# Router weights fetched with one 128-partition DMA per block in a mixture-of-experts and state-space layer

## The chip, the core and the metric

The kernel runs on one core of a Trainium2 chip. A core has TensorE (PE, matrix products), VectorE (DVE), ScalarE (ACT), GpSimd (POOL), SyncE (SP, here used to issue transfers) and 16 DMA engines that carry the transfers. The engines run beside each other and wait for each other through semaphores. The metric is the device time in microseconds (us) of one execution, lower is better; times given for a kernel are medians over runs. A later profile of one execution gives the times of single instructions.

## What is computed

The input is 8 sequences of 512 tokens with 128 channels. The reference, cut to what matters:

```
x = x + 0.5 * ffn(layernorm(x))      # expert layer
x = x + mamba(layernorm(x))          # state-space mixer: scan over the sequence
x = x + 0.5 * ffn(layernorm(x))      # the same expert layer again

ffn(x):  probs = softmax(x @ router_w + router_b)      # 64 experts
         tw, ti = top_k(probs, 8);  tw = tw / sum(tw)
         for each expert e (64, hidden width 32):
             h  = silu(x @ W1[e] + b1[e]) @ W2[e] + b2[e]
             cw = sum(where(ti == e, tw, 0))           # weight of e for each token
             acc += cw[:, None] * h
         + two shared experts of hidden width 256
```

All arithmetic is float32 or split into two float32r parts. Every expert is computed for every token, and the weight `cw` is zero where the router did not choose it.

## The kernel before, in words

The expert layer runs 16 times: for each of 8 sequences once ahead of the mixer and once behind it. One such pass is called a run. The list RUNS orders them, and the mixers of the 8 sequences are laid between runs 1 and 14, so runs 0 and 15 have no mixer work beside them, and runs 1 and 14 little of it.

A run has 20 blocks of 128 hidden channels: 4 blocks of the shared experts and then 16 routed blocks. A routed block holds four experts of 32 channels each, so its hidden tensor is 128 partitions by 512 tokens, and expert q of the block owns partitions 32q to 32q+31. For each block n:

- TensorE makes `up_ps` with three products (lines 352 to 354), one block per slot, into one of three PSUM banks;
- ScalarE applies SiLU in place (line 512);
- VectorE multiplies by the router weights and writes `hidden` (line 648, function gated). This frees the slot of the gate ring and the PSUM bank;
- TensorE adds the block to `acc_ps` (line 366), three slots later.

The router weights reach VectorE through `gates`, a ring of GATE_RING = 4 buffers of 128 partitions by 512. Each of the four 32-partition groups of a buffer must hold one expert's 512 weights, repeated on 32 partitions. To make that, SyncE first writes the transposed weights of a run from the on-chip tensor `weights` to `gate_rows`, an array in device memory of shape (2, 4, 16, 512) (function rows_out, four transfers, line 285). Then, for each routed block j, it reads row (q, j) for the four q and repeats it on 32 partitions (function gate_in, line 294, four transfers). g counts the routed blocks over the whole kernel, from 0 to 255.

SyncE works through one list in order. For block g it waits until block g-4 was multiplied (semaphore gated), and for the first block of a run also until the rows written by rows_out have landed. The transfers of a run's weights (rows_out of run r) stand in this list behind the gate transfers of the run before. TensorE waits at block n+3 for the multiplication of block n, since the PSUM bank is the same one.

The order of the work on the other engines is written out by slot numbers (RT, MT) and has no bearing on the lines above except through waits.

Of the kernel before, what the change touches and what calls it, by code (L numbers as in the profile page):

```python
# [13 lines left out]
BATCHES, SEQ = 8, 512  # L14
TPB = SEQ // P
E, HE = 64, 32
# [6 lines left out]
EPB = P // HE  # L23
# [27 lines left out]
GATE_RING = 4  # L51
# [31 lines left out]
def runs_at(n):  # L83

    return [(r, n - run_start(r)) for r in range(len(RUNS)) if RT["stats"] <= n - run_start(r) <= RT["store"]]
# [11 lines left out]
def block_of(n):  # L97
    return n % BLOCKS


def is_routed(n):
    return block_of(n) >= SHARED


def nth_routed(n):
    return n // BLOCKS * ROUTED + block_of(n) - SHARED
# [61 lines left out]
def done(sem, n):  # L168

    return sem, max(n + 1, 0)  # L170
# [110 lines left out]
def sync_program(sp, nc, m, s, a, out):  # L281
    def rows_out(r):
        sp.wait_ge(*done(s["weights"], r))
        for q in range(EPB):
            sp.dma_start(m.gate_rows[r % 2, q, :, :], m.weights[q * HE:q * HE + ROUTED, r % 2, :]
                         ).then_inc(s["rows_out"], 16)

    def gate_in(n):
        r, j, g = n // BLOCKS, block_of(n) - SHARED, nth_routed(n)
        if j == 0:  # L290
            sp.wait_ge(s["rows_out"], (r + 1) * EPB * 16)
        sp.wait_ge(*done(s["gated"], g - GATE_RING))
        for q in range(EPB):
            sp.dma_start(m.gates[q * HE:(q + 1) * HE, g % GATE_RING, :],  # L294
                         m.gate_rows[r % 2, q, j:j + 1, :].to_broadcast([HE, SEQ])
                         ).then_inc(s[f"gate_in{g % GATE_RING}"], 16)

    def store(r):
        b = RUNS[r][1]
        sp.wait_ge(*done(s["x_updated"], r))  # L300
        sp.dma_start(out[b], m.x[:, b, :]).then_inc(s["stored"], 16)

    sp.dma_start(m.x[:, 0, :], a["x"][:, 0, :]).then_inc(s["x0_in"], 16)
    sp.dma_start(m.w1_raw[:, 0:SHARED * P], a["w1"][:, 0:SHARED * P]).then_inc(s["w1_shared_in"], 16)
    sp.dma_start(m.w1_raw[:, SHARED * P:], a["w1"][:, SHARED * P:]).then_inc(s["w1_routed_in"], 16)
    sp.dma_start(m.w2[:, :], a["w2"]).then_inc(s["w2_in"], 16)
    sp.dma_start(m.x[:, 1, :], a["x"][:, 1, :]).then_inc(s["x1_in"], 16)
    sp.dma_start(m.win_raw, a["win"]).then_inc(s["win_in"], 16)
    sp.dma_start(m.x[:, 2:, :], a["x"][:, 2:, :]).then_inc(s["x_in"], 16)
    for n in range(-LEAD, SLOTS + TAIL):  # L310
        for r, rel in runs_at(n):
            if rel == RT["rows_out"]:
                rows_out(r)
        if 0 <= n < SLOTS and is_routed(n):
            gate_in(n)
        for r, rel in runs_at(n):
            if rel == RT["store"] and RUNS[r][0] == 1:
                store(r)
    sp.wait_ge(s["stored"], 16 * BATCHES)
# [317 lines left out]
def vector_program(dve, nc, m, s):  # L637
# [5 lines left out]
    def gated(n):  # L643
        g = nth_routed(n)
        dve.wait_ge(*done(s["down_done"], n - RING))
        dve.wait_ge(s[f"gate_in{g % GATE_RING}"], (g // GATE_RING + 1) * EPB * 16)
        dve.wait_ge(*done(s["silu_done"], n))
        nc.vector.tensor_tensor(m.hidden[:, n % RING, :], m.up_ps[n % UP_BANKS][:, :],  # L648
                                m.gates[:, g % GATE_RING, :], ALU.mult).then_inc(s["gated"], 1)
# [203 lines left out]
    for n in range(-LEAD, SLOTS + TAIL):  # L853
        if 0 <= n < SLOTS and is_routed(n):
            gated(n)
        for c in range(BLOCKS // W1_CHUNK):
            if n == WT["lo"][c] and LO_ENGINE[c] == "dve":
                w1_lo(c)
        if n == WT["mixer_lo"]:
            mixer_weights()  # L860
        for b, rel in mixers_at(n):
            norm(b, rel)
            mixer(b, rel)
        for r, rel in runs_at(n):
            router(r, rel)
# [172 lines left out]
```

## Time and profile before

| | |
|---|---|
| median of 3 runs | 793.53 us (792.33 to 794.29) |
| profiled execution | 794.56 us |
| its span, first to last instruction | 791.5 us |
| mean granted TensorE clock | 0.972 of full |
| TensorE busy | 725.0 us (92%) |
| VectorE busy | 460.9 us (58%) |
| ScalarE busy | 454.1 us (57%) |
| GpSimd busy | 250.1 us (32%) |
| gate transfers | 1024 of 64 KB, 2.0 us from issue to landing |

TensorE's busy time contains waiting that the profile cannot tell from work, since matmuls are pipelined and their ends are modelled. SyncE's issuing is not counted as busy, so it stands in none of these shares; it is seen in the chain of waits as "SPq" and in SyncE's timeline.

### The profile page before, as it was taken

The page shows a single profiled execution, that of the slowest core. Times are in us where ns is not written, and L with a number is a line of the kernel's source. Part 1 is how long each engine was busy: PE and PEld are TensorE (multiplying, and loading weights), DVE is VectorE, ACT ScalarE, POOL GpSimd, SP SyncE. Part 2 cuts the span into 40 slices and gives each one's busy share as a digit, 9 for nine tenths or more (in the row PEclk, how much of TensorE's full clock was granted, in tenths as well). Part 3 has the DMA queues.
Part 4 walks back from the last instruction along what each step waited for, and adds up shares of the span by engine and source line. Part 5 has one row for each costly group of instructions (what it writes and reads, how often), then busy time and mean ns, then how long its engine had stood idle before and what let it go on. Part 6 is the DMA issues. An engine that isn't in the chain of part 4 may idle for free.

```text
span 791.5 us, 10587 instructions
## 1 busy us (share of the span) xinstructions
PE 725.0 (92%) x2992; PEld 484.5 (61%) x2992; DVE 460.9 (58%) x1273; ACT 454.1 (57%) x761; POOL 250.1 (32%) x412
## 2 busy tenths in 40 slices
PE   1999979997999799979997999799979997999997
PEld 1655646764666477646665776476647764776663
DVE  4255475666576666656765765567557655673433
ACT  3455757566556564655674647555746475454542
POOL 4112053415331543154314431443144324431100
PEclk9999999998999899999998999899989999999999
DMA  7445433232233232322332333323323323244453
GB/s 273 106 121 125 125 77 98 74 90 86 67 94 97 61 101 80 99 87 83 96 87 67 97 92 85 87 67 94 87 66 101 94 81 99 82 105 123 116 138 103
DMA packets 53705, 77.44 MB, mean 98 GB/s; under 512 B 17808, under 2 KB 17936, under 8 KB 53264
## 3 DMA queue, kind: packets, MB, share of 16 engines
q1 hardware_dynamic: 53360, 76.49, 34.8%
q8 instruction: 24, 0.39, 0.2%
q10 hardware_dynamic: 288, 0.29, 0.1%
q14 instruction: 33, 0.27, 0.1%
HBM read 72.51 MB, written 4.19 MB: 97 GB/s over the span
## 4 chain that ended last, share of the span: by engine, by line
PE 56%; DVE 21%; ACT 11%; issue 4%; SPq 3%; DMA 3%; POOL 2%; DVEq 0%; POOLq 0%; ACTq 0%
PE acc_ps L366 21%; PE up_ps L352 6%; PE up_ps L353 5%; PE up_ps L354 5%; DVE hidden L648 5%; DVE gate_chan L757 4%; SPq L294 3%; PE b_ps L334 2%; ACT up_ps L512 2%; PE d_ps L486 2%; PE b_ps L383 2%; PE acc_ps L370 2%; ACT L530 1%; ACT L523 1%; DMA gates<-gate_rows 1%
## 5 line engine op out<-in xcount | busy, mean ns | idle before, releaser
L366 PE MATMUL acc_ps<-hidden,w 128*128 128x512 f32 x640 | 332.7, 606 | 0.9 <-DVE hidden L648 0.9
L648 DVE TENSOR_TENSOR hidden<-up_ps,gates 128x512 f32<-128x512 f32 x256 | 173.4, 687 | 256.9 <-ACT up_ps L512 223.5
L512 ACT ACTIVATE up_ps<-up_ps,small 128x512 f32<-128x512 f32 x256 | 168.1, 662 | 222.1 <-PE up_ps L354 221.7
L352 PE MATMUL up_ps<-xn_hi,w_hi 128*128 128x512 f32 x320 | 247.5, 773 | 13.3 <-DVE hidden L648 13.3
L353 PE MATMUL up_ps<-xn_lo,w_hi 128*128 128x512 f32 x320 | 128.5, 402 | 0.0
L354 PE MATMUL up_ps<-xn_hi,w_lo 128*128 128x512 f32 x320 | 128.1, 400 | 0.0
L366 PEld LDWEIGHTS acc_ps<-hidden,w 128*128 128x128 f32 x640 | 110.5, 192 | 23.9 <-issue 6.9
L352 PEld LDWEIGHTS up_ps<-xn_hi,w_hi 128*128 128x128 f32 x320 | 62.1, 194 | 97.3 <-issue 58.2
L353 PEld LDWEIGHTS up_ps<-xn_lo,w_hi 128*128 128x128 f32 x320 | 62.2, 194 | 70.3 <-issue 69.6
L354 PEld LDWEIGHTS up_ps<-xn_hi,w_lo 128*128 128x128 f32 x320 | 61.5, 192 | 14.9
L512 ACT ACTIVATE hidden<-up_ps,small 128x512 f32<-128x512 f32 x64 | 44.0, 688 | 35.0 <-PE up_ps L354 34.0
L910 POOL TENSOR_TENSOR seg_hi<-dA_hi,upto 128x512 fp32r<-128x512 f32 x32 | 33.3, 1040 | 74.6 <-DVE dA_lo L747 74.6
L924 POOL TENSOR_TENSOR dx_after<-tok,dt_after 128x256 f32<-128x256 f32 x24 | 15.8, 660 | 100.1 <-ACT tok L592 100.1
L883 POOL TENSOR_TENSOR xn_lo<-r_xT,xn_hi 128x512 fp32r<-128x512 f32 x16 | 20.9, 1304 | 76.2 <-ACT xn_hi L520 76.2
L334 PE MATMUL b_ps<-ident,r_xn 128*128 128x128 f32 x64 | 11.7, 314 | 27.3 <-DVE r_xn L672 27.3
L757 DVE SCALAR_TENSOR_TENSOR gate_chan<-d_ps,small,gate_chan 128x511 f32<-128x511 f32 (+2 forms) x48 | 35.7, 744 | 0.7
L486 PEld LDWEIGHTS d_ps<-dx,mix 128*128 128x128 f32 x256 | 33.6, 191 | 1.7
L912 POOL TENSOR_TENSOR seg_lo<-dA_lo,upto 128x512 fp32r<-128x512 f32 x32 | 33.3, 1040 | 0.0
L926 POOL TENSOR_TENSOR dx<-tok,dt 128x256 f32<-128x256 f32 x32 | 21.3, 667 | 35.5 <-ACT tok L592 35.5
L486 PE MATMUL d_ps<-dx,mix 128*128 128x64 f32 x256 | 32.0, 268 | 0.0
L586 ACT ACTIVATE gate_chan<-gate_chan 128x512 f32<-128x512 f32 x32 | 20.3, 636 | 15.9 <-DVE gate_chan L757 15.9
L334 PEld LDWEIGHTS b_ps<-ident,r_xn 128*128 128x128 f32 x64 | 8.4, 160 | 30.4 <-issue 29.7
(178 smaller groups left out, 1098.9 us busy)
## 6 DMA issues: line engine op xcount, KB each, us to landing
gates<-gate_rows SPq DMA_DIRECT2D x1024, 64.0 KB, 2.0
gate_rows<-weights SPq DMA_DIRECT2D x64, 32.0 KB, 1.7
out_x<-x_res SPq DMA_DIRECT2D x8, 256.0 KB, 2.2
x_res<-in_x SPq DMA_DIRECT2D x1, 1536.0 KB, 13.6
w<-in_w SPq DMA_DIRECT2D x1, 1280.0 KB, 10.5
gate_chan<-in_w SPq DMA_DIRECT2D x1, 1024.0 KB, 7.9
x_res<-in_x SPq DMA_DIRECT2D x2, 256.0 KB, 7.2
seg<-in_win SPq DMA_DIRECT2D x1, 386.0 KB, 10.9
```

The source lines that it names most:

```text
L294: sp.dma_start(m.gates[q * HE:(q + 1) * HE, g % GATE_RING, :], m.gate_rows[r % 2, q, j:j + 1, :].to_broadcast([HE, SEQ])).then_inc(s[f"gat ...
L334: last = nc.tensor.transpose(o[:, t * P:(t + 1) * P], tile, m.ident[:, :])
L352: nc.tensor.matmul(o, wh, m.xn_hi[:, r % 2, :], start=True, stop=False)
L353: nc.tensor.matmul(o, wh, m.xn_lo[:, r % 2, :], start=False, stop=False)
L354: nc.tensor.matmul(o, wl, m.xn_hi[:, r % 2, :], start=False, stop=True).then_inc(s["up_ready"], 1)
L366: nc.tensor.matmul(m.acc_ps[:, :], m.w2[:, k * P:(k + 1) * P], m.hidden[:, n % RING, :], start=k == 0, stop=k == BLOCKS - 1).then_inc(s["d ...
L486: last = nc.tensor.matmul(d_ps[:, h * HD:(h + 1) * HD], m.mix[:, t % 2, h, :], m.dx[:, t % 2, h * HD:(h + 1) * HD], start=True, stop=True)
L512: nc.scalar.activation(o if is_routed(n) else m.hidden[:, n % RING, :], o, ACT.Silu, bias=m.small[:, C_B1 + block_of(n):C_B1 + block_of(n) ...
L648: nc.vector.tensor_tensor(m.hidden[:, n % RING, :], m.up_ps[n % UP_BANKS][:, :], m.gates[:, g % GATE_RING, :], ALU.mult).then_inc(s["gated ...
L757: nc.vector.scalar_tensor_tensor(m.chan[:, c, back:], m.bank[bank][:, 0:SEQ - back], m.conv_w[:, c, TAPS - 1 - back:TAPS - back], m.chan[: ...
L910: nc.gpsimd.tensor_tensor(m.seg_hi[:, t, :, :], m.dA_hi[:, t, :].bitcast(F32).unsqueeze(2).to_broadcast([P, NH, P]), upto, ALU.mult)
L912: nc.gpsimd.tensor_tensor(m.seg_lo[:, t, :, :], m.dA_lo[:, t, :].bitcast(F32).unsqueeze(2).to_broadcast([P, NH, P]), upto, ALU.mult).then_ ...
```

## The change

The four transfers of a routed block become one. Its source is a walk over the same rows of `gate_rows` in three levels: 4 experts, 32 repetitions with step 0, 512 numbers. Its destination is the whole buffer: 128 partitions of 512 numbers. VectorE's wait counts 16 for a block instead of 64. The bytes are the same, 256 KB a block.

```
-        for q in range(EPB):
-            sp.dma_start(m.gates[q * HE:(q + 1) * HE, g % GATE_RING, :],
-                         m.gate_rows[r % 2, q, j:j + 1, :].to_broadcast([HE, SEQ])
-                         ).then_inc(s[f"gate_in{g % GATE_RING}"], 16)
+        sp.dma_start(m.gates[:, g % GATE_RING, :],
+                     m.gate_rows[r % 2, :, j, :].unsqueeze(1).to_broadcast([EPB, HE, SEQ])
+                     ).then_inc(s[f"gate_in{g % GATE_RING}"], 16)
...
-        dve.wait_ge(s[f"gate_in{g % GATE_RING}"], (g // GATE_RING + 1) * EPB * 16)
+        dve.wait_ge(s[f"gate_in{g % GATE_RING}"], (g // GATE_RING + 1) * 16)
```

On SyncE, the list before from the last two input loads to the gates of run 0 (gate_rows are the rows in device memory, gates the ring of buffers; a row's size is that of its destination):

```order
L308 DMA seg<-in_win 128x772
L309 DMA x_res<-in_x 128x3072
L285 DMA gate_rows<-weights 16x512 [waits weights]
L285 DMA gate_rows<-weights 16x512 x3
L294 DMA gates<-gate_rows 32x512 [waits gated,rows_out]
L294 DMA gates<-gate_rows 32x512 x3
L294 DMA gates<-gate_rows 32x512 [waits gated]
```

and the same part now:

```order
L307 DMA seg<-in_win 128x772
L308 DMA x_res<-in_x 128x3072
L285 DMA gate_rows<-weights 16x512 [waits weights]
L285 DMA gate_rows<-weights 16x512 x3
L293 DMA gates<-gate_rows 128x1x512 [waits gated,rows_out]
L293 DMA gates<-gate_rows 128x1x512 [waits gated] x15
```

Before, the last row stands 15 times in a run, each time with three more transfers behind it that wait for nothing. Now a run has 16 gate transfers instead of 64, each with a wait of its own. Nothing else moved: the instructions of the other four engines stand in the order in which they stood.

## Rows read from the trace of the kernel before

**Rows 1.** The page: span, DMA packets, main queue, gate and row transfers
```profile
span 791.5 us, 10587 instructions
...
DMA packets 53705, 77.44 MB, mean 98 GB/s; under 512 B 17808, under 2 KB 17936, under 8 KB 53264
...
gates<-gate_rows SPq DMA_DIRECT2D x1024, 64.0 KB, 2.0
gate_rows<-weights SPq DMA_DIRECT2D x64, 32.0 KB, 1.7
```

**Rows 2.** The page, chain that ended last: share of the span by engine
```profile
PE 56%; DVE 21%; ACT 11%; issue 4%; SPq 3%; DMA 3%; POOL 2%; DVEq 0%; POOLq 0%; ACTq 0%
```

**Rows 3.** Waits: engine line <- releaser: us in total, times, longest
```profile
DVE hidden L648 <- DMA gates<-gate_rows: 26.4, 16, 8.8
...
SPq L294 <- DVE hidden L648: 224.1, 131, 6.7
...
SPq L294 <- DMA gate_rows<-weights: 18.9, 16, 1.2
```

**Rows 4.** SyncE's timeline, merged: start us, length us, line, transfers
```profile
24.78 31.18 SPq L294 DMA_DIRECT2D gates<-gate_rows  x64
...
59.34 31.04 SPq L294 DMA_DIRECT2D gates<-gate_rows  x64
...
93.51 45.20 SPq L294 DMA_DIRECT2D gates<-gate_rows  x64
...
142.72 48.65 SPq L294 DMA_DIRECT2D gates<-gate_rows  x64
...
714.94 10.22 SPq L294 DMA_DIRECT2D gates<-gate_rows  x20
...
752.95 9.14 SPq L294 DMA_DIRECT2D gates<-gate_rows  x20
```

**Rows 5.** Chain in order of time, end of run 15: start us, us, what
```profile
778.23 0.42 SPq L294
778.69 0.42 SPq L294
...
782.87 2.00 DMA gates<-gate_rows
```

**Rows 6.** VectorE's timeline at run ends and in run 15 [idle before <-releaser]
```profile
57.67 0.69 DVE L648 TENSOR_TENSOR hidden<-up_ps,gates 128x512 f32<-128x512 f32 x1 [1.01 <-DMA gates<-gate_rows]
...
93.50 0.68 DVE L648 TENSOR_TENSOR hidden<-up_ps,gates 128x512 f32<-128x512 f32 x1
...
751.51 0.69 DVE L648 TENSOR_TENSOR hidden<-up_ps,gates 128x512 f32<-128x512 f32 x1 [1.99 <-DMA gates<-gate_rows]
757.31 0.69 DVE L648 TENSOR_TENSOR hidden<-up_ps,gates 128x512 f32<-128x512 f32 x1 [5.11 <-ACT up_ps L512]
...
768.81 0.69 DVE L648 TENSOR_TENSOR hidden<-up_ps,gates 128x512 f32<-128x512 f32 x1 [0.86 <-ACT up_ps L512]
770.37 0.69 DVE L648 TENSOR_TENSOR hidden<-up_ps,gates 128x512 f32<-128x512 f32 x1 [0.86 <-ACT up_ps L512]
...
783.14 0.69 DVE L648 TENSOR_TENSOR hidden<-up_ps,gates 128x512 f32<-128x512 f32 x1 [1.09 <-DMA gates<-gate_rows]
784.94 0.69 DVE L648 TENSOR_TENSOR hidden<-up_ps,gates 128x512 f32<-128x512 f32 x1 [1.11 <-DMA gates<-gate_rows]
```

**Rows 7.** Stretches: us, busy by engine, PE clock, DMA share, GB/s (last three columns)
```profile
3.60:4.40 0.80, 0.00 (x0) 0.00 (x0) 0.00 (x0) 0.00 (x0) 0.00 (x0) 1.00 0.99 357
...
6.00:10.00 4.00, 1.09 (x4) 0.72 (x4) 1.72 (x5) 1.03 (x2) 1.21 (x2) 1.00 1.02 424
...
753.00:785.00 32.00, 31.79 (x102) 18.36 (x100) 11.04 (x17) 13.06 (x20) 0.00 (x0) 1.00 0.49 140
```

**Rows 8.** Chain in order of time, TensorE at the lower and full clock
```profile
425.63 1.71 PE acc_ps L366 x2
...
429.05 0.43 PE up_ps L352
...
432.54 0.86 PE acc_ps L366 x2
433.39 0.23 PE up_ps L352
```

## The prediction

> **What bounds the kernel now.** I read the page first, then the waits, SyncE's timeline, and VectorE's timeline at the ends of the runs. Over the whole span the chain that ended last lies on the compute engines for 56 + 21 + 11% [rows 2]; SyncE's issuing and the transfers hold 3% each, together some 47 us of 791.5. VectorE waits for a gate only 16 times, 26.4 us in all [rows 3]. SyncE on its side waits 224.1 us for VectorE to free a buffer: over most of the kernel the gates are early.
>
> Where the gates are late is seen in SyncE's timeline [rows 4]. A run's 64 issues take 31.18 us in run 0 and 31.04 us in run 1, but 45 to 49 us in runs such as those from 93.51 and 142.72, beside which the mixers run. An issue takes 0.42 us and the next starts 0.46 us after it [rows 5], so 64 x 0.46 = 29.6 us: runs 0, 1 and 15 go at SyncE's pace of 4 x 0.46 = 1.86 us a block, and so does the end of run 14. At the end of run 15 VectorE's multiplications start 1.8 us apart, each after waiting for a gate; earlier in the run, with gates in hand, they stand 1.56 us apart behind ScalarE (768.81, 770.37) [rows 6]. That 1.56 us is TensorE's pace: 0.86 for the down product and 3 x 0.23 for the up products [rows 8].
>
> **What the change removes.** Three of four issues a block. SyncE's own price falls from 1.86 us to about 0.46 us a block, if one issue of three levels costs what one of two does; between 0.42 and 1.9 us it stays below everything that follows, so I put no price on it. Of the 64 completions a block 48 or more vanish, which nobody waits for singly.
>
> **What it adds: fewer DMA engines.** The page counts 17,808 packets under 512 B [rows 1]. 1,105 transfers x 16 completions are 17,680, and the 128 rows of 304 B of the router bias make 17,808: every transfer of this kernel ends on all 16 engines. All have 16, 32 or 128 as the outermost count on both sides. The new source has 4 outermost (the experts), then 32 repetitions. If a transfer is dealt to the engines by its outermost count, only 4 of the 16 get work, and each moves one expert's 32 rows of 2 KB, 64 KB, where now it moves 4 x 2 rows, 16 KB. No row here has an outermost count under 16, so this is a reading of the count and not a measurement; 16 engines is the other end, and is a rival below.
>
> The Trainium skill (DMA: Bandwidth & Descriptors, "Why a DMA increments its semaphore by 16 and not by 1") says that the number of engines is the largest up to 16 that divides the slowest dimension above 1 of both sides; by it 4 engines, as I take it. The 17,808 agrees for counts of 16, 32 and 128, and no run so far shows 4.
>
> How long 64 KB take on one engine is bounded by three stretches [rows 7]. While large rows were loaded, 424 GB/s at a share of 1.02 of 16 engines is 26.0 GB/s each: 2.52 us. While mostly 2 KB rows stood queued at the start, 357 / (0.99 x 16) = 22.5 GB/s: 2.91 us. In run 15, where 16 engines read the same few rows at once, 140 / (0.49 x 16) = 17.9 GB/s: 3.67 us. Now four engines each read a row of their own from a standing queue, which is nearest to the first two, so I take 2.75 us a block, and keep 2.5 and 3.7 as the ends. This is above 1.86 and above TensorE's 1.56: where the kernel was paced by SyncE it is now paced by four DMA engines.
>
> The latency: a gate transfer lands 2.00 us after its start [rows 5], with two packets on each engine. With 32 on one engine it is 2.0 + 30 x 2.75/32 = 4.6 us. From the first issue of a block to the last landing it was 3 x 0.46 + 2.0 = 3.4 us, so 1.2 us more.
>
> **The sum.** A run that is paced by the gates now takes, from its first gate issue to the start of its last multiplication, 4.6 + 15 x 2.75 + 0.1 = 45.9 us. Before [rows 4, 6]:
> - run 0: 57.67 - 24.78 = 32.9, so 13.0 more;
> - run 1: 93.50 - 59.34 = 34.2, so 11.7 more;
> - run 14: 751.51 - 714.94 = 36.6, so 9.3 more;
> - run 15: 784.94 - 752.95 = 32.0, so 13.9 more.
> That is +47.9 us. The 12 runs between take 714.94 - 93.51 = 621.4 us, 51.8 each, against 16 x 2.75 = 44.0 of transfer. On the average the four engines keep up, with only 15% to spare. But blocks come in bursts 1.5 to 2 us apart between the mixers' steps, and with four buffers a burst of more than four can overtake the transfers. I price this at 0 to 12 us and take 5, less than half a microsecond a run. The delays of the end runs are not won back there, since behind them the chain is compute.
>
> At the seams SyncE must write the next run's rows behind the gates still queued on the four engines. Between run 14 and 15 the first gate is issued 752.95 - 751.51 = 1.4 us after the last multiplication began, and is used at 757.31 after four shared blocks on TensorE. Its 4.6 us of latency end at 757.6, so the seam costs 0.3 us at most twice, which I leave out.
>
> Total 47.9 + 5 = +53 us on the profiled execution's 794.56 us (span 791.5 and 3 us around it), so 847.5; that execution lies 1 us above the median of 793.53, so the forecast is 846.5 us. Each 0.1 us on the 2.75 is worth 6 us in the end runs alone, and some 2 more between. For 2.52 us it is 794 + 34 + 1 = about 829; for 3.0 about 794 + 64 + 14 = 872.
>
> TensorE idles 1.2 of every 2.75 us in the end runs. At the lower clock (1.2 GHz), which it had after its standstill ahead of 425 us, the down product took 1.71 and an up product 0.43, so a block 3.0 us [rows 8]. In run 15 the granted clock was 1.00 throughout [rows 7]. Should it fall there now, blocks would cost up to 0.25 us more, 60 x 0.25 = 15 us at most, which only widens the range upward.
>
> **Rivals.**
> A. The change gains: the transfer is dealt to 16 engines after all, by the 128 partitions of the destination. Then each engine has 8 rows, 8 x 2.75/32 = 0.7 us a block, far below 1.56, and SyncE's 1.86 is gone. The 20 or so blocks that arrive just in time gain 1.86 - 1.56 = 0.3 us each, 6 us, and the starts of runs 0 and 1 some 0.9 us each (3.4 against 2.0 + 6 x 2.75/32 = 2.5 us to the first gate): -8 us, 785.5. The place is the same end runs; it decides from 8 engines up, where a block costs 2.75/2 = 1.4 us of transfer, less than TensorE's 1.56. For it: the destination's outermost count is 128, as the loads' of 2 KB rows. Against it: the source has to be walked too. The skill's table (same page, "Rules for kernel authors") advises one 128-partition transfer over two halves; by it the gain would be of this kind, -8 us, and rows 3 and 4 bear out that issuing does bound the end runs.
> B. Four engines, but at the pace of the crowded stretch, 3.67 us a block. Then all runs are paced by them: an end run takes 5.4 + 15 x 3.67 + 0.1 = 60.6 (5.4 = 2.0 + 30 x 3.67/32), +26.7 over the mean of 33.9, +107 for four; the 12 between need at least 58.7 each against 51.8, +83. Sum +190, 984 us. For it: only this stretch shows repeated reads of one row. Against it: there sixteen engines ask for the same row together.
> C. Nothing measurable: all 16 engines work and what SyncE saves is eaten by a dearer issue of the three-level walk (0.46 to 1.9 us a block). 793.5.
>
> **How the numbers follow.** Four engines at 2.5 to 3.0 us: 0.62, with its own range 825 to 875. Four engines between 3.0 and 3.5 us, or the clock falling: 0.15, 875 to 950. B: 0.09. A: 0.10. C: 0.04. About 0.3% (2.4 us) is what a measurement of this kernel tells from no change. Faster 0.10 (A), same 0.04 (C), slower 0.86. The range leaves out A and C below and B above, with its neighbours beyond 3.4 us: 815 to 930.
>
> **What would show it.** Small packets fall to 4 completions a gate transfer: 17,680 - 1024 x 16 + 256 x 4 = 2,320, plus 128, under 512 B. The gate transfers' median from issue to landing rises from 2.0 to 4.6 us or more. VectorE waits for gates at nearly every block of runs 0, 1, 14 and 15, with starts 2.75 us apart. SyncE's and the transfers' part of the chain grows to about 20% of the span, nearly all of it DMA. The forecast is wrong if the small packets number 17,808 - 768 x 16 = 5,520 (16 engines, rival A), and its size is wrong if the spacing in run 15 is not near 2.75 us.

## The result and the profile after

The changed kernel takes 868.87 us (median of 4 runs, 865.85 to 872.04) against 793.48: 1.095 times the time before, 95% interval 1.090 to 1.100. That is 75 us slower, where 53 were forecast. The profiled execution took 870.77 us, its span is 868.7, 77.2 more than before. The lines of the page that answer to [rows 1, 2]:

```profile
span 868.7 us, 9819 instructions
...
DMA packets 38339, 77.33 MB, mean 89 GB/s; under 512 B 2448, under 2 KB 2576, under 8 KB 37904
...
PE 50%; DMA 20%; DVE 15%; ACT 8%; issue 4%; POOL 2%; SPq 1%; DVEq 0%; ACTq 0%; POOLq 0%
...
gates<-gate_rows SPq DMA_DIRECT2D x256, 256.0 KB
```

The small packets are 2,448 = 2,320 + 128, the number worked out for four completions a gate transfer. For these transfers the page gives no time from issue to landing, so the forecast rise from 2.0 to 4.6 us cannot be read there; run 15 below gives it for one gate. The transfers' share of the chain rose from 3% to 20%. The waits show where they are met (engine line <- releaser: us in total, times, longest):

```profile
DVE hidden L647 <- DMA gates<-gate_rows: 113.8, 52, 11.9
...
SPq L293 <- DVE hidden L647: 552.7, 184, 11.6
...
SPq L293 <- DMA gate_rows<-weights: 63.1, 16, 7.9
```

VectorE waits for gates 52 times instead of 16 [rows 3]. SyncE waits far more than before for VectorE, which only says that it has little to issue. It also waits 63.1 us for the rows, before 18.9. Now SyncE's timeline (start us, length us, transfers) and VectorE's around run 15:

```profile
24.80 37.98 SPq L293 DMA_DIRECT2D gates<-gate_rows  x16
...
72.90 37.28 SPq L293 DMA_DIRECT2D gates<-gate_rows  x16
...
120.25 41.86 SPq L293 DMA_DIRECT2D gates<-gate_rows  x16
...
766.09 7.41 SPq L293 DMA_DIRECT2D gates<-gate_rows  x5
...
813.71 7.42 SPq L293 DMA_DIRECT2D gates<-gate_rows  x5
```

```profile
819.90 0.69 DVE L647 TENSOR_TENSOR hidden<-up_ps,gates 128x512 f32<-128x512 f32 x1 [6.15 <-DMA gates<-gate_rows]
...
855.40 0.69 DVE L647 TENSOR_TENSOR hidden<-up_ps,gates 128x512 f32<-128x512 f32 x1 [1.98 <-DMA gates<-gate_rows]
858.08 0.69 DVE L647 TENSOR_TENSOR hidden<-up_ps,gates 128x512 f32<-128x512 f32 x1 [1.98 <-DMA gates<-gate_rows]
860.74 0.69 DVE L647 TENSOR_TENSOR hidden<-up_ps,gates 128x512 f32<-128x512 f32 x1 [1.97 <-DMA gates<-gate_rows]
```

The multiplications stand 2.67 us apart, each behind a gate, where it was 1.8 [rows 6]. The first of run 15 starts at 819.90, the last at 860.74. The last multiplications of runs 0, 1 and 14 start at 72.24, 119.62 and 813.06. From the first gate issue to the last multiplication the end runs take 47.4, 46.7, 47.0 and 47.0 us instead of 32.9, 34.2, 36.6 and 32.0: +14.5, +12.5, +10.4, +15.0, together +52.5. From the first gate of run 2 to that of run 14 it is 766.09 - 120.25 = 645.8 instead of 621.4: +24.4. The seams between and the tail make the remaining 0.3 of the 77.2 us.

### The profile page after: what moved, and what is told of

Read it like the earlier page. It is cut to its first block, busy times and chain, and to the rows that moved or that the text cites. A ratio compares the mean times of both kernels' runs of the same rounds, so it can differ in the third digit from the quotient of the medians.

```text
span 868.7 us, 9819 instructions
## 1 busy us (share of the span) xinstructions
PE 752.3 (87%) x2992; PEld 490.6 (56%) x2992; DVE 464.5 (53%) x1273; ACT 454.8 (52%) x761; POOL 249.8 (29%) x412
## 2 busy tenths in 40 slices
DMA packets 38339, 77.33 MB, mean 89 GB/s; under 512 B 2448, under 2 KB 2576, under 8 KB 37904
## 4 chain that ended last, share of the span: by engine, by line
PE 50%; DMA 20%; DVE 15%; ACT 8%; issue 4%; POOL 2%; SPq 1%; DVEq 0%; ACTq 0%; POOLq 0%
PE acc_ps L365 18%; DMA gates<-gate_rows 16%; PE up_ps L351 4%; PE up_ps L352 4%; PE up_ps L353 4%; DVE gate_chan L756 4%; DVE hidden L647 4%; DMA gate_rows<-weights 3%; PE d_ps L485 3%; PE b_ps L333 2%; ACT up_ps L511 2%; PE b_ps L382 1%; PE acc_ps L369 1%; DVE r_xn L671 1%; DVE xn L717 1%
## 5 line engine op out<-in xcount | busy, mean ns | idle before, releaser
L365 PE MATMUL acc_ps<-hidden,w 128*128 128x512 f32 x640 | 341.5, 620 | 3.9 <-DVE hidden L647 3.9
L351 PE MATMUL up_ps<-xn_hi,w_hi 128*128 128x512 f32 x320 | 240.9, 753 | 42.4 <-DVE hidden L647 42.3
L365 PEld LDWEIGHTS acc_ps<-hidden,w 128*128 128x128 f32 x640 | 113.3, 197 | 27.6 <-issue 6.5
```

Of the source, the lines that this page charges most:

```text
L351: nc.tensor.matmul(o, wh, m.xn_hi[:, r % 2, :], start=True, stop=False)
L365: nc.tensor.matmul(m.acc_ps[:, :], m.w2[:, k * P:(k + 1) * P], m.hidden[:, n % RING, :], start=k == 0, stop=k == BLOCKS - 1).then_inc(s["d ...
```

## The experiments

Theory 1 is that of the prediction: the source's outermost count deals a transfer to that many of the 16 DMA engines, and four of them pace the kernel. Theory 2, the rival: one long transfer with a source of three levels is slow in itself.

**Sixteen engines, one transfer (e1).** The rows are written four times over, so that the source begins with 4 experts x 4 copies:

```
-  dma_start(m.gate_rows[r % 2, q, :, :], m.weights[...])
+  dma_start(m.gate_rows[r % 2, q, :, :, :].rearrange("c j n -> j c n"),
+            m.weights[...].unsqueeze(1).to_broadcast([ROUTED, COPIES, SEQ]))
...
-  m.gate_rows[r % 2, :, j, :].unsqueeze(1).to_broadcast([EPB, HE, SEQ])
+  m.gate_rows[r % 2, :, :, j, :].rearrange("q c n -> (q c) n").unsqueeze(1).to_broadcast(
+      [EPB * COPIES, HE // COPIES, SEQ])
```

> One transfer a block as in the changed kernel, but the rows in device memory are written four times over, so the source's outermost count is 16 (4 experts x 4 copies) with 8 repetitions behind it. The same 128 rows of 2 KB are moved a block; the writing of a run's rows grows from 128 KB to 512 KB. Theory 1 (the outermost count of 4 confines the transfer to four engines, and these pace the end runs): with 16 engines a block needs about 0.7 us of transfer, the gates are never late behind TensorE's 1.56 us, and the time falls below the kernel before, 784 to 789 us; packets under 512 B number 1,105 - 768 = 337 transfers x 16 = 5,392, plus 128. Theory 2 (one long transfer of three levels is slow in itself: its issue, its descriptors, its single completion): no better than the changed kernel, about 869 us, with the spacing of 2.67 us kept in the last run.

Measured: 793.86 us, ratio to the kernel before 1.003 (1.000 to 1.006). The 75 us are gone, with one transfer of three levels a block kept, and with its issue as long as in the changed kernel (515 ns, there 510): theory 2 falls. The gain below the kernel before did not come. Its packets and the end of run 15:

```profile
DMA packets 44483, 83.64 MB, mean 105 GB/s; under 512 B 5520, under 2 KB 5648, under 8 KB 44048
```

```profile
787.15 0.69 DVE L650 TENSOR_TENSOR hidden<-up_ps,gates 128x512 f32<-128x512 f32 x1 [0.86 <-ACT up_ps L514]
788.70 0.69 DVE L650 TENSOR_TENSOR hidden<-up_ps,gates 128x512 f32<-128x512 f32 x1 [0.86 <-ACT up_ps L514]
```

The spacing is 1.55 us behind ScalarE, which is TensorE's pace: rival A's step is there. On the profiles the last multiplications of runs 14 and 15 come 2.1 us sooner behind that of run 13 than before, but those of runs 0 and 1 together 4.8 us later. At the start two things delay the first gate: its issue waits for the copies (27.71 us, before 24.78), and it lands later. The first multiplication starts at 31.62 us, in the kernel before at 28.12:

```profile
31.62 0.69 DVE L650 TENSOR_TENSOR hidden<-up_ps,gates 128x512 f32<-128x512 f32 x1 [12.39 <-DMA gates<-gate_rows]
```

Over all gates this form takes longer from issue to landing than the 2.0 us of the transfers before, although each of 16 engines has only 8 rows (us, min/median/max):

```profile
DMA to landing us min/median/max: 3.1/3.7/5.6
```

Rival A had counted 2.5 us. So e1 does not show what one transfer on 16 engines would be worth without the copies.

**Eight engines (e2).** The same with two copies, COPIES = 2.

> The same with two copies: outermost count 8, repetitions 16, so eight engines with 16 rows each. Theory 1: 16 x 0.084 = 1.34 us of transfer a block, still under TensorE's 1.56 us, so the time is within 4 us of the run with 16 engines, 785 to 792 us, and not half way to 869; small packets 256 x 8 + 81 x 16 + 128 = 3,472. Theory 2: about 869 us.

Measured: 796.98 us, ratio 1.004 (1.002 to 1.007), with 3,472 packets under 512 B as expected. The time lies 3 us above that of 16 engines, and above the 785 to 792 written down: the gain that the band held was missing here too. At the end of run 15 VectorE waits for gates, and the last multiplications show the pace of eight engines, 1.32 us a block where 1.34 was expected:

```profile
787.34 0.69 DVE L650 TENSOR_TENSOR hidden<-up_ps,gates 128x512 f32<-128x512 f32 x1 [0.63 <-DMA gates<-gate_rows]
788.66 0.69 DVE L650 TENSOR_TENSOR hidden<-up_ps,gates 128x512 f32<-128x512 f32 x1 [0.63 <-DMA gates<-gate_rows]
```

Between 8 and 4 engines lie over 70 us, between 16 and 8 only 3: the large loss comes where the engines' pace (1.32 us a block with 8, 2.67 with 4) has passed TensorE's 1.56.

**Four transfers, still on four engines (e3).** The kernel before, with the repetition written in two levels:

```
-  m.gate_rows[r % 2, q, j:j + 1, :].to_broadcast([HE, SEQ])
+  m.gate_rows[r % 2, q, j:j + 1, :].unsqueeze(1).to_broadcast([4, HE // 4, SEQ])
```

> The kernel before, with its four transfers a block of 32 partitions each, but the repetition of a row written as 4 x 8 instead of 32, so the source's outermost count is 4. Bytes, issues and waits are those of the kernel before. Theory 1: every one of the four transfers runs on the same four engines with 8 rows each, 32 rows a block on each engine as in the changed kernel, so the time is that of the changed kernel, 860 to 880 us, and in the last run the multiplications stand 2.7 us apart. Theory 2 (the single long transfer is the cause): 793 us, as before.

Measured: 868.54 us, ratio 1.097 (1.092 to 1.102). The number of transfers and their bytes are those of the kernel before; only the way in which the zero step is written differs, and the whole loss is back. The page counts 5,520 small packets: 1,024 x 4 for the gates, 81 x 16 for the other transfers, and 128. VectorE in run 15:

```profile
844.73 0.69 DVE L648 TENSOR_TENSOR hidden<-up_ps,gates 128x512 f32<-128x512 f32 x1 [1.99 <-DMA gates<-gate_rows]
847.41 0.69 DVE L648 TENSOR_TENSOR hidden<-up_ps,gates 128x512 f32<-128x512 f32 x1 [1.99 <-DMA gates<-gate_rows]
```

The multiplications stand 2.68 us apart without any joined transfer. But the edit moved a second price, the issue: 601 ns instead of 421. SyncE's gates, all of the kernel and then in run 15, and one wait of the chain:

```profile
L294 SPq DMA_DIRECT2D gates<-gate_rows x1024: 600/601/907, 24.8 to 855.0; - x171
```

```profile
827.00 28.64 SPq L294 DMA_DIRECT2D gates<-gate_rows  x44
```

```profile
839.25 5.41 DMA gates<-gate_rows
```

SyncE alone would need 28.64 / 11 = 2.60 us a block here. The last transfer of a block takes 5.41 us to VectorE; for the first block of run 15, with no earlier gates queued, it took 818.92 - 815.57 = 3.35. So a queue builds up at the four engines, and they are the slower of the two, by little. By an estimate from 2.60 against 2.68, issuing would have cost almost as much by itself, and e3 cannot part the two. The pair that does is the changed kernel and e1: the issues are equally long, SyncE waits for VectorE most of the time (552.7 us in the changed kernel), and the number of engines decides over the 75 us. The copies that e1 adds are more to write and can have won nothing of them by that.

**Two engines (e5).** Two transfers a block, each over two experts, so each with an outermost count of 2:

```
+  for h in range(2):
+      sp.dma_start(m.gates[h * 64:(h + 1) * 64, g % GATE_RING, :],
+                   m.gate_rows[r % 2, 2 * h:2 * h + 2, j, :].unsqueeze(1).to_broadcast([2, HE, SEQ]))
```

VectorE's wait counts 32 for a block; the edit is cut to the transfers.

> Each block in two transfers, each with a source of two experts outermost, so by theory 1 both run on the same two engines with 64 rows of 2 KB a block on each: 64 x 0.0836 = 5.35 us a block, double the 2.67 us of the changed kernel. All 16 runs are then paced by the gates: at least 16 x 16 x 5.35 = 1370 us plus the latency of each run, 1420 to 1500 us. Should the pace depend on something else than the number of engines (the length of one transfer, which is halved here), the time stays at or under 869 us.

Measured: 1493.62 us (one execution), near the upper end of the band, with 2,448 small packets (512 x 2 for the gates). The spacing is the doubled one, 5.35 us, in nearly every block of the end runs; here in a middle run:

```profile
721.01 0.69 DVE L648 TENSOR_TENSOR hidden<-up_ps,gates 128x512 f32<-128x512 f32 x1 [4.06 <-issue]
726.36 0.69 DVE L648 TENSOR_TENSOR hidden<-up_ps,gates 128x512 f32<-128x512 f32 x1 [2.52 <-DMA gates<-gate_rows]
731.71 0.69 DVE L648 TENSOR_TENSOR hidden<-up_ps,gates 128x512 f32<-128x512 f32 x1 [4.40 <-DMA gates<-gate_rows]
```

**Eight gate buffers (e4).** The changed kernel with one number altered, to see what the middle runs lost and why:

```
-GATE_RING = 4
+GATE_RING = 8
```

> The changed kernel with eight gate buffers instead of four. It tells apart what the changed kernel lost in the 12 middle runs (24 us from the first gate of run 2 to the first gate of run 14) and in the four end runs (52 us). If the middle runs lose because a burst of blocks overtakes four buffers, eight buffers take most of the 24 us away, while the end runs, paced by four engines at 2.67 us a block, gain only at their starts: 835 to 850 us. If instead the middle loss is the lower TensorE clock alone, or the rows of the next run that are queued behind the gates, it stays at 860 to 870 us, since eight buffers put more gates ahead of these rows.

Measured: 846.03 us, ratio 1.067 (1.062 to 1.073), some 23 us less than the changed kernel. First gate of run 2 and of run 14 in SyncE's timeline:

```profile
120.29 34.85 SPq L293 DMA_DIRECT2D gates<-gate_rows  x16
```

```profile
741.27 3.03 SPq L293 DMA_DIRECT2D gates<-gate_rows  x5
```

741.27 - 120.29 = 621.0 us, against 645.8 with four buffers and 621.4 in the kernel before: the middle loss is gone whole, and the end runs still take 47 us. So the loss hung on having only four buffers. Over these stretches VectorE waited for gates (the changed kernel, then eight buffers):

```profile
DVE hidden L647 <- DMA gates<-gate_rows: 6.4, 6, 2.0
```

```profile
DVE hidden L647 <- DMA gates<-gate_rows: 1.2, 1, 1.2
```

6.4 us are not 24.4. From last multiplication to last multiplication, runs 4, 7 and 10 lost nothing against the kernel before. Runs 2, 5, 8 and 11 lost 1.8, 3.2, 2.4 and 3.0 us: their last blocks come in a burst, and the gates hold it up (one late gate at 335.65 us in run 5). The runs behind them lost again, runs 3, 6 and 9 3.3, 4.7 and 3.5 us, run 12 0.6. Just there, behind runs 2, 5 and 8, TensorE's clock is low where it was full before. One such stretch in the changed kernel, behind the last block of run 2, and the same place with eight buffers, each with the sum over the middle (us, busy by engine, granted clock, DMA share, GB/s):

```profile
171.70:175.10 3.40, 3.35 (x8) 2.23 (x9) 2.27 (x4) 0.60 (x1) 0.00 (x0) 0.50 0.18 44
...
120.25:766.09 645.84, 591.45 (x2481) 401.14 (x2482) 390.99 (x1066) 373.22 (x637) 223.80 (x362) 0.94 0.24 83
```

```profile
169.10:172.50 3.40, 3.40 (x14) 2.21 (x13) 2.12 (x4) 1.95 (x6) 0.77 (x3) 1.00 0.27 64
...
120.29:741.27 620.98, 577.51 (x2475) 393.72 (x2476) 388.46 (x1065) 372.07 (x636) 223.97 (x362) 0.96 0.24 87
```

The short stretches hold 8 matmuls at the lower clock and 14 at the full one. Over the middle the granted clock is 0.94 against 0.96 (0.96 in the kernel before too): at half rate for about 2 x 0.06 x 646 = 78 us and 2 x 0.04 x 621 = 50. The difference of some 28 us at half rate holds up to 14 us of lost matmul time. With the 6.4 us of direct waits this is some 20 of the 24.4 us. How it divides exactly was not measured, and eight buffers moved a third thing as well: the rows of runs 3, 6, 9 and 12 land 6.0 to 6.8 us after their issue in the changed kernel, and 1.7 here.

**Rows from ScalarE, changed kernel (e6).** The four writes of a run's rows are issued on ScalarE's queue right behind its copy of the weights, not on SyncE's behind the gates of the run before:

```
+            act.wait_ge(*done(s["gated"], (r - 1) * ROUTED - 1))
+            for q in range(EPB):
+                act.dma_start(m.gate_rows[r % 2, q, :, :], m.weights[q * HE:q * HE + ROUTED, r % 2, :]
+                              ).then_inc(s["rows_out"], 16)
```

> The changed kernel, with the four writes of a run's rows issued by ScalarE right behind its copy of the weights, instead of by SyncE behind the gates of the run before. If the rows wait because they stand in one queue behind gates on the four busy engines, they now land 2 to 4 us after their issue and the gates of the next run follow without a gap: the SyncE wait of 63 us for the rows falls under 15, the starts of runs 1, 14 and 15 gain up to 6 us each and the seams of the middle runs a little: 845 to 860 us. If the pace of four engines alone counts, since the queue is never empty in the end runs except at its start, the time stays at 865 to 872 us.

Measured: 853.2 us, ratio 1.077 (1.072 to 1.083), some 16 us less than the changed kernel. The chain of the changed kernel ahead of run 15 shows what was removed:

```profile
805.09 8.61 DMA gate_rows<-weights
813.70 0.02 issue
813.71 0.54 SPq L293
```

A write of 32 KB lands 8.61 us after its issue, behind up to four gates that are still queued on the busy engines. From ScalarE's queue the same write is issued earlier and lands 4.5 us behind its issue, with gates queued as before. Moved, it lets the first gates of a run load early: the first multiplications of run 15 wait for ScalarE and not for gates:

```profile
801.33 0.69 DVE L650 TENSOR_TENSOR hidden<-up_ps,gates 128x512 f32<-128x512 f32 x1 [4.11 <-ACT up_ps L510]
```

Where the time was won: on the profiles, which lie 21 us apart (spans of 847.5 and 868.7), run 1 and run 15 end 4.3 and 3.7 us sooner behind the run before them, and from the last multiplication of run 1 to that of run 13 it is 748.76 - 115.38 = 633.4 us, against 645.8 in the changed kernel and 621.8 in the kernel before. So this move, with four buffers kept, takes back half of the middle loss too: the queued rows have a share in it, and bursts against four buffers are not its only cause.

One expected number missed: SyncE's wait for the rows grew to 100.6 us instead of falling under 15. It now reaches that wait earlier, before the weights exist, and has nothing else to do; its length is no price.

**The same on the kernel before (e7, e9).**

> The kernel before with only the writes of the rows moved to ScalarE, the control for the two other runs. Rows wait 1.2 us a run there and the gates are early in the middle runs; 1.7 us of issuing is added to ScalarE a run. Expected 786 to 796 us, no difference that stands out; were ScalarE's issuing dear, 16 x 1.7 = 27 us more at most.

> The kernel before with the rows issued by ScalarE, measured a second time, since its first measurement gave 789.3 against 793.9 us, an interval of 0.990 to 0.996. If the gain is real (the first gate of runs 1, 14 and 15 can be loaded before the last blocks of the run ahead are done), the ratio falls between 0.990 and 0.997 again; if it was chance, the interval holds 1.

Measured: 789.28 us, ratio 0.993 (0.990 to 0.996), and again 787.11 us, ratio 0.993 (0.990 to 0.997). This version is faster than both kernels, by 0.7% and about 9%. A price of ScalarE's issuing does not show.

**Both together (e8).** One transfer on 16 engines from run 1 on, run 0 as before, the rows with their copies from ScalarE.

> One transfer a block on 16 engines (four copies of the rows) for runs 1 to 15, four transfers a block and one copy in run 0, where the four copies delayed the first gate by 3.5 us, and the rows issued by ScalarE ahead of the last gates of the run before. Runs 14 and 15 are then paced by TensorE (1.56 us a block, 3 us gained over the kernel before, as in the run with 16 engines), run 0 is as before and the copies are hidden: 785 to 790 us, faster than both kernels by half a percent or more. If ScalarE's issuing lies on the path, 790 to 800 us.

Measured: 801.76 us, ratio 1.010 (1.008 to 1.012). The expectation was wrong: this is slower than either part. Near the seam of runs 0 and 1 VectorE shows

```profile
53.71 0.69 DVE L663 TENSOR_TENSOR hidden<-up_ps,gates 128x512 f32<-128x512 f32 x1 [1.16 <-DMA gates<-gate_rows]
58.05 0.69 DVE L663 TENSOR_TENSOR hidden<-up_ps,gates 128x512 f32<-128x512 f32 x1 [3.64 <-DMA gates<-gate_rows]
```

a gate late by 3.64 us beside the first of these writes, which carry 512 KB where e7's carry 128. That would account for part; where the rest of the 12 us over e7 goes was not taken apart.

## Why the prediction was right in kind and short in size

- **Four engines.** Shown. Small packets 2,448, as forecast. With an outermost count of 16, 8, 4 (the changed kernel) and 2 the number of completions is that count, and the spacing follows: 1.55 behind TensorE, then 1.32, 2.67 and 5.35 us behind the gates, so 32 rows take one engine about 2.67 us throughout. The Trainium skill's rule on the number of engines (DMA: Bandwidth & Descriptors, "Why a DMA increments its semaphore by 16 and not by 1"), by which it is the largest number up to 16 that divides the outermost dimension above 1 of both sides, agrees with the small packets of all these runs: 5,520, 3,472, 2,448 and 2,448. The Trainium skill's advice to use one 128-partition transfer (same page, "Rules for kernel authors") is borne out neither way: on 16 engines, with the copies that this took, one transfer stood at 1.003.
- **The pace, 2.75 us a block.** Measured 2.67. That the crowded stretch's 3.67 would not apply held, and so rival B did not occur. The single packets of that trace say why: in run 15 of the kernel before the median 2 KB packet takes 84 ns, 32 of them 2.69 us, and a slow part of them (one in ten takes over 190 ns) lifts the mean to 111, from which the 3.67 came. On the four engines that slow part is gone: the mean is 87 ns between 820 and 860 us.
- **The latency, 4.6 us.** Measured 819.90 - 813.71 = 6.2 us from the first issue to the multiplication, so 6.1 to the landing, since a multiplication starts some 0.07 us behind it (784.94 - 784.87 in [rows 5, 6]). This term was short by 1.5 us a run; it had taken the fixed part from a transfer of 32 partitions. With the pace's 0.08 x 15 = 1.2 us in the other direction that makes +1.2 us for four runs. The other 3.4 of the 4.6 us are single longer steps in each end run. In runs 14 and 15 one step of 3.3 us follows the store of 256 KB (`out_x`) between the gates; the sum had no term for it. In runs 0 and 1 they were not taken apart.
- **The middle runs, +5 us.** This step failed: the price of bursts that overtake four buffers was set at "less than half a microsecond a run", and it was 24.4 us, 2 a run. The mechanism was named, but its size lay above the 0 to 12 us it had been given. Two things were left out of it: TensorE's clock can fall behind a held-up burst, which was weighed for the end runs only, and the rows of the next run wait behind the queued gates (6.0 to 8.6 us to landing at 7 of the 15 seams), where the seams had been left out at 0.3 us. Eight buffers took the whole loss away, the moved rows half of it; the shares of the three parts stay open.
- **The clock in the end runs.** In run 15 it stayed at full between the first gate and the last multiplication, although TensorE waits a microsecond and more in every block. It did fall at the start of runs 0 and 1 and behind the last block, each time after TensorE had worked little: 0.96 us between 31.8 and 35.2 us, 1.18 between 83.0 and 86.4, 1.12 between 857.8 and 861.2 (granted clock third from the end):

```profile
35.20:38.60 3.40, 2.80 (x7) 1.79 (x8) 1.15 (x3) 1.08 (x2) 0.45 (x1) 0.50 0.26 98
...
86.40:89.80 3.40, 3.40 (x7) 1.76 (x6) 1.71 (x5) 0.57 (x2) 1.27 (x1) 0.50 0.26 97
...
813.70:861.00 47.30, 34.65 (x100) 17.39 (x100) 11.29 (x18) 12.61 (x19) 0.00 (x0) 1.00 0.26 94
...
861.20:868.60 7.40, 3.16 (x6) 1.22 (x6) 0.92 (x2) 0.69 (x1) 0.00 (x0) 0.50 0.09 35
```

  The tail behind the last multiplication is 8.0 us long instead of 6.6.
- **The seams.** From the last multiplication of a run to the next gate's issue their length hardly changed, but e6 shows 16 us that could be had by moving the rows: on SyncE's queue a small urgent write waits for large ones. In the kernel before the same move gives 5 to 6 us, more than the reading of rows 3 (1.2 us a run) lets one expect.
- **Rivals A and C.** Neither occurred. The step of A was seen in e1, but its 8 us were not: there the copies and the longer landing took them. C's dearer issue was 0.51 us instead of 0.42.

The sum was +53 where +77.2 on the profile was right: 19 us of the miss lie in the middle runs and 5 in the end runs.

## What to carry to other kernels

Look at the outermost count of both sides of a transfer before joining several: a small one (here 4, from a broadcast by groups) leaves most DMA engines idle, and the count of small packets on the profile's page tells how many work. Compare the pace of the engines that are left with that of the compute for a block. Where they are near each other, price the bursts by the depth of the ring, and the clock behind each held-up burst. A small transfer that others wait for does not belong behind large ones on one queue.

## What was not expected of the hardware

- A gate's first landing took 6.1 us with 32 rows of 2 KB on each of four engines. The pace gives 2.67 of these, so 3.4 us are fixed, where the 2.00 us of [rows 5] held 1.8 beside its two rows. In e1 the median landing of 3.7 us leaves 3.0 beside 8 rows an engine: so most of the added fixed time is there with 16 engines too, and seems to come with the one long transfer.
- With eight buffers the issue itself began to block (count, then min/median/max in ns of one issue; four buffers: 509/510/757):

```profile
L293 SPq DMA_DIRECT2D gates<-gate_rows x256: 509/2038/5147, 24.6 to 821.6; - x128
```

  SyncE is held at an issue once several 256 KB transfers are queued on four engines, so that a deeper ring does not simply queue more. In e5, with 128 KB transfers on two engines and four buffers, the median issue took 2.55 us.
- The same bytes in four transfers a block cost 75 us more (e3) when a repetition of 32 is written as 4 x 8: the completions fell from 16 to 4 a transfer, and one issue grew from 0.42 to 0.60 us.
